# The first norms of batches 1 to 7 moved into attention's slots, attention weights loaded ahead of x

**Profiler page.** The page is one execution under the profiler, slowest core; times in us unless marked ns, Lnnn a source line. Parts: engine busy times, 40 slices in busy tenths (PEclk is TensorE's granted clock), DMA queues, the critical chain, the costliest instruction groups (busy, mean ns, idle before and its releaser), DMA issues.

```text
span 3020.5 us, 50514 instructions
## 1 busy us (share of the span) xinstructions
PE 2881.9 (95%) x20115; PEld 1591.2 (53%) x20115; DVE 1874.7 (62%) x3379; ACT 955.8 (32%) x1456; POOL 945.5 (31%) x703
## 2 busy tenths in 40 slices
PE   3799999999998899999999999999999999999999
PEld 2467777777777544444444444444444444444444
DVE  7666666666665766566566556656556655655565
ACT  2465666566566311111111111111111111111112
POOL 3376777677676213011111102201111110210120
PEclk8799999999999999999999999999999999999999
DMA  3333443343344200100100100100010010010002
GB/s 139 91 110 95 113 118 93 100 120 97 94 120 127 105 1 0 43 1 0 42 1 0 42 1 0 40 3 0 0 42 1 0 42 1 0 42 1 0 0 98
DMA packets 93179, 145.07 MB, mean 48 GB/s; under 512 B 6352, under 2 KB 54480, under 8 KB 92880
## 3 DMA queue, kind: packets, MB, share of 16 engines
q1 hardware_dynamic: 93008, 142.64, 15.3%
HBM read 100.67 MB, written 41.94 MB: 47 GB/s over the span
## 4 chain that ended last, share of the span: by engine, by line
PE 66%; DVE 1%; issue 0%; ACT 0%; DVEq 0%; ACTq 0%
PE bank L80 22%; PE bank L82 22%; PE bank L81 22%; DVE mid_hi L1412 0%; DVE x_all L1539 0%; DVE mid L1409 0%; PE bank L1335 0%; DVE mid_lo L1414 0%; ACT L1345 0%; DVEq L1214 0%; PE bank L1283 0%; ACT yT L1399 0%; DVE x_stats L1450 0%; DVE x_t L1446 0%; DVE mean_var L1457 0%
## 5 line engine op out<-in xcount | busy, mean ns | idle before, releaser
L1343 ACT ACTIVATE silu_t<-bank,g_unscale 128x512 f32<-128x512 f32 x512 | 352.1, 688 | 1629.3 <-PE bank L82 1629.3
L1409 DVE SCALAR_TENSOR_TENSOR mid<-bank,mid_scale,silu_t 128x512 f32<-128x512 f32 x512 | 384.2, 750 | 762.4 <-PE bank L82 762.4
L1131 POOL TENSOR_TENSOR p_lo<-p,p_hi 128x1280 f16<-128x1280 f32 x128 | 341.7, 2669 | 200.7 <-ACT p_hi L1033 200.2
L1414 DVE TENSOR_TENSOR mid_lo<-mid,mid_hi 128x512 f16<-128x512 f32 x512 | 384.1, 750 | 17.6
L80 PE MATMUL bank<-hT_hi,w_even 128*128 (+1 forms) x1024 | 388.1, 379 | 2.0 <-ACT silu_t L1347 1.9
L80 PE MATMUL bank<-hT_hi,w_odd 128*128 (+1 forms) x1024 | 388.1, 379 | 0.0
L81 PE MATMUL bank<-hT_lo,w_odd 128*128 (+1 forms) x1024 | 388.1, 379 | 0.0
L82 PE MATMUL bank<-hT_hi,w_odd 128*128 (+1 forms) x1024 | 388.1, 379 | 0.0
L81 PE MATMUL bank<-hT_lo,w_even 128*128 (+1 forms) x1024 | 388.1, 379 | 0.0
L82 PE MATMUL bank<-hT_hi,w_even 128*128 (+1 forms) x1024 | 388.1, 379 | 0.0
L1412 DVE CAST mid_hi<-mid 128x512 f16<-128x512 f32 x512 | 267.4, 522 | 17.6
(11 more groups left out here) (217 smaller groups left out, 5036.6 us busy)
## 6 DMA issues: line engine op xcount, KB each, us to landing
rows<-qk_split SPq DMA_DIRECT2D x64, 512.0 KB, 3.6
w_even<-rows SPq DMA_DIRECT2D x128, 256.0 KB, 4.4
w_even<-rows SPq DMA_DIRECT2D x128, 128.0 KB, 2.6
w_f<-wg SPq DMA_DIRECT2D x10, 1024.0 KB, 5.1
w_f<-wu SPq DMA_DIRECT2D x10, 1024.0 KB, 7.2
w_f<-wd SPq DMA_DIRECT2D x10, 1024.0 KB, 9.6
x_all<-x SPq DMA_DIRECT2D x8, 512.0 KB, 9.0
x_t<-x SPq DMA_DIRECT2D x8, 512.0 KB, 6.0
```

What stands on the lines that cost most here:

```text
L1131: nc.gpsimd.tensor_tensor(p_lo[:, h % 2, :], p32[:, h % 2, :], p_hi[:, h % 2, :], ALU.subtract).then_inc(p_lo_done, 1)
L1343: nc.scalar.activation(silu_t[:, j % RING], g_bank[j % 2][:], ACT.Silu, scale=g_unscale[:, p:p + 1]).then_inc(silu_done, 1)
L1409: nc.vector.scalar_tensor_tensor(mid32[:, j % 2], u_bank[j % 2][:], mid_scale[:, p:p + 1], silu_t[:, j % RING], ALU.mult, ALU.mult).then_i ...
L1414: nc.vector.tensor_tensor(mid_lo[:, j % RING], mid32[:, j % 2], mid_hi[:, j % RING], ALU.subtract).then_inc(mlo_done, 1)
```

**Old kernel.**

| what | value |
|---|---|
| time, median of 3 runs | 3023.54 us (3022.05 to 3023.8) |
| profiled execution | 3022.28 us |
| its span | 3020.5 us |
| TensorE (PE) busy | 2881.9 us, 95% of the span |
| VectorE (DVE), ScalarE (ACT), GpSimd (POOL) busy | 1874.7, 955.8, 945.5 us |
| chain that ended last | 66% on PE, L80 to L82 |
| L1131 POOL p_lo, x128 | 341.7 us busy |
| L824 DVE row_max, x512 | 227.2 us busy |

**Task.**

```python
mod = (silu(c) @ wmod).reshape(8, 6, 1, 256)
sa, ca, ga, sb, cb, gb = (mod[:, i] for i in range(6))
ga, gb = (sign(g) * max(abs(g), 0.25) for g in (ga, gb))
h = layernorm(x) * (1 + ca) + sa          # x: 8 batches x 512 rows x 256
x = x + ga * attention(h, wqkv, wo)       # 16 heads of 64, rotary, causal softmax
h = layernorm(x) * (1 + cb) + sb
x = x + gb * sum(silu(h @ wg[e]) * (h @ wu[e]) @ wd[e] for e in range(8))
```

**Change tried.** The setup norms batch 0 alone, loads wqkv in two halves behind batch 0's rows, and VectorE takes the low part of these weights over from GpSimd. Batches 1 to 7 are normed within attention by functions of their own, from a buffer `x_next` that holds one batch: statistics in slot 13 (VectorE), scale and shift in slot 13 (GpSimd), normalising in slot 14 (ScalarE), transposes in slot 15 (TensorE), modulation in slot 0 of the next batch (ScalarE) and the low part in slot 1 (VectorE). Batch b's slot 15 turns batch b + 2; batch 1 is turned in slot 3 of batch 0.

```diff
-                    for b in range(B):
-                        sp.dma_start(x_all[...], ...).then_inc(x_in[b // 4], 16)
-                    sp.dma_start(wqkv_f[:], wqkv).then_inc(p_w_in, 16)
+                    sp.dma_start(x_first[:], x_v[:, 0:TT, :]).then_inc(x_in, 16)
+                    for k in range(KC):
+                        sp.dma_start(wq(wqkv_f, k), wq(wqkv, k)).then_inc(wq_in[k], 16)
                     sp.dma_start(wo_f[:]...).then_inc(wo_in, 16)
+                    sp.dma_start(x_next[:], x_v[:, TT:2 * TT, :]).then_inc(next_in, 16)
...
-                    nc.gpsimd.tensor_scalar(wqkv_f[:], wqkv_f[:], alpha[:, 2:3], 1.0, ALU.mult, ALU.mult).then_inc(wq_scaled, 1)
-                    pool.wait_ge(wq_scaled, 1)
-                    nc.gpsimd.tensor_tensor(wqkv_lo..., wqkv_f[:], wqkv_hi..., ALU.subtract)
...
+                    weights_hi(0)
+                    act.wait_ge(tr_full, 1)
+                    act.wait_ge(ln_set, 2)
+                    for k in range(KC):
+                        last = nc.scalar.activation(h32[:, k], ln_bank[k][:], ACT.Identity, scale=ln_mul[:, 0, k, 0:1],
+                                                    bias=ln_add[:, 0, k, 0:1])
...
+                    nc.scalar.activation(flat(hT_hi[:, 0]), flat(h32[:]), ACT.Copy).then_inc(hhi_done, 1)
+                    weights_hi(1)
...
+                    weights_lo(0)
+                    dve.wait_ge(hhi_done, 1)
+                    nc.vector.tensor_tensor(flat(hT_lo[:, 0]), flat(h32[:]), flat(hT_hi[:, 0]), ALU.subtract)
+                    weights_lo(1)
...
-                    with dve.Fori(0, B // 2 - 1) as bb:
-                        for p in range(2):
-                            normalised(2 * bb + 2 + p, p)
-                            halves(2 * bb + p, p)
...
+            def entering(b, h, after):
+                at = H * b + h - after
+                if at == HG - 1:
+                    return 1
+                return at // H + 2 if at % H == H - 1 and 0 <= at // H <= B - 3 else 0
...
+                        if n >= G:
+                            pe.wait_ge(n_lo, b + 1)
...
+                    def turn_next(n, t):
+                        pe.wait_ge(n_xhat, n)
+                        pe.wait_ge(pair_free, t)
+                        for k in range(KC):
+                            for tt in range(TT):
+                                last = nc.tensor.transpose(pair[k][:, tt * P:(tt + 1) * P], xhat[:, tt, k * P:(k + 1) * P], ident32[:])
+                        last.then_inc(pair_full, 1)
...
+                            elif entering(b, h, 0):
+                                turn_next(entering(b, h, 0), turn(b, h))
...
+                            if entering(b, h, 2):
+                                next_lo(entering(b, h, 2))
+                            if entering(b, h, -2):
+                                next_statistics(entering(b, h, -2))
...
+                            n = entering(b, h, 1)
+                            if n:
+                                next_modulated(n, turn(*earlier(b, h, 1)), 6 if n == 1 else rope_no(b - 1, 5, K) + 1)
                             exponents(b, h)
                             probabilities_hi(b, h)
...
+                            if n:
+                                next_hi(n, turn(*earlier(b, h, 1)))
+                            if entering(b, h, -1):
+                                next_normalised(entering(b, h, -1))
...
+                            if entering(b, h, -2):
+                                next_deviations(entering(b, h, -2))
```

More of the change, by code:

```diff
@@ L110, in adaln_block_kernel @@
         xhat = sb(ctx, "xhat", [P, TT, C])
-        mean_var = sb(ctx, "mean_var", [P, TT * B, 2])
-        var_eps = sb(ctx, "var_eps", [P, TT * B])
-        rstd = sb(ctx, "rstd", [P, TT * B])
+        mean_var = sb(ctx, "mean_var", [P, TT, 2])
+        var_eps = sb(ctx, "var_eps", [P, TT])
+        rstd = sb(ctx, "rstd", [P, TT])
         shift = sb(ctx, "shift", [P, TT])
@@ L208, in adaln_block_kernel @@
         gate_rows = sb(attn, "gate_rows", [P, B, C])
+        x_next = sb(attn, "x_next", [P, TT, C])
+        n_stats = sb(attn, "n_stats", [P, TT, 6])
+        n_mean_var = sb(attn, "n_mean_var", [P, TT, 2])
+        n_var = sb(attn, "n_var", [P, TT])
+        n_rstd = sb(attn, "n_rstd", [P, TT])
+        n_shift = sb(attn, "n_shift", [P, TT])
         cos_t = sb(attn, "cos_t", [P, S])
@@ L220, in adaln_block_kernel @@
         with ExitStack() as st:
[L221 to L224, removed]
+            h32 = sb(st, "h32", [P, KC, S])
+            ln_bank = (bank[6], bank[7])
+            x_first = sb(st, "x_first", [P, TT, C])
             wqkv_f = sb(st, "wqkv_f", [P, KC * G * 6 * P])
@@ L229, in adaln_block_kernel @@
             c_silu = sb(st, "c_silu", [P, KC, B])
-            stats = sb(st, "stats", [P, B * TT, 6])
             one_c = sb(st, "one_c", [P, 2, KC, B])
-            amax = sb(st, "amax", [P, 6])
-            amax_all = sb(st, "amax_all", [P, 6])
+            amax = sb(st, "amax", [P, 7])
+            amax_all = sb(st, "amax_all", [P, 7])
             bound = sb(st, "bound", [P, 4])
@@ L240, in adaln_block_kernel, with wq @@
             consts = [0]
-            x_in = (sem(st, "x_in_first"), sem(st, "x_in_second"))
-            p_w_in, wo_in, c_in, table_in = (sem(st, n) for n in ("w_in", "wo_in", "c_in", "table_in"))
-            gate_done, rows_full, wq_scaled = (sem(st, n) for n in ("gate_done", "rows_full", "wq_scaled"))
+            WQ = G * 6 * P
+            def wq(w, k):
+                return w[:, k * WQ:(k + 1) * WQ] if len(w.shape) == 2 else w[:, k].rearrange("p g n -> p (g n)")
+            x_in, next_in = sem(st, "x_in_first"), sem(st, "x_in_next")
+            wq_in = (sem(st, "wq_in_first"), sem(st, "wq_in_second"))
+            wo_in, c_in, table_in = (sem(st, n) for n in ("wo_in", "c_in", "table_in"))
+            gate_done, rows_full = (sem(st, n) for n in ("gate_done", "rows_full"))
             silu_done, mod_full, p_amax_done, p_amax_reduced, chain, bn_done = (
@@ L248, in adaln_block_kernel @@
                 sem(st, n) for n in ("var_done", "rstd_done", "alpha_done", "wq_hi_done", "wo_hi_done"))
-            const_pool, xhat_done, tr_full, h32_done, hhi_done, hlo_done = (
-                sem(st, n) for n in ("const_pool", "xhat_done", "tr_full", "h32_done", "hhi_done", "hlo_done"))
+            const_pool, ln_set, xhat_done, tr_full, h32_done, hhi_done = (
+                sem(st, n) for n in ("const_pool", "ln_set", "xhat_done", "tr_full", "h32_done", "hhi_done"))
             with nc.Block() as block:
@@ L254, in _ @@
                 def _(sp):
+                    x_v = x.rearrange("(n p) c -> p n c", p=P)
                     sp.dma_start(c_f[:], cT).then_inc(c_in, 16)
                     sp.dma_start(wmod_f[:], wmod.rearrange("(k p) n -> p k n", p=P)).then_inc(c_in, 16)
-                    for b in range(B):
-                        sp.dma_start(x_all[:, b * TT:(b + 1) * TT, :],
-                                     x.rearrange("(n p) c -> p n c", p=P)[:, b * TT:(b + 1) * TT, :]).then_inc(x_in[b // 4], 16)
-                    sp.dma_start(wqkv_f[:], wqkv).then_inc(p_w_in, 16)
+                    sp.dma_start(x_first[:], x_v[:, 0:TT, :]).then_inc(x_in, 16)
+                    for k in range(KC):
+                        sp.dma_start(wq(wqkv_f, k), wq(wqkv, k)).then_inc(wq_in[k], 16)
                     sp.dma_start(wo_f[:].rearrange("p (c n) -> p c n", n=C),
                                  wo.rearrange("(c p) n -> p c n", p=P)).then_inc(wo_in, 16)
+                    sp.dma_start(x_next[:], x_v[:, TT:2 * TT, :]).then_inc(next_in, 16)
                     sp.dma_start(cos_t[:], cosT).then_inc(table_in, 16)
@@ L265, in _ @@
                     sp.wait_ge(table_in, 32)
+                    sp.wait_ge(next_in, 16)
                 @block.gpsimd
@@ L278, in _ @@
                                                  compare_op=ALU.not_equal, fill=1.0, base=0, channel_multiplier=1))
+                    link(nc.gpsimd.memset(neg_half[:], -0.5))
                     link(nc.gpsimd.memset(ident_bf[:], 0.0))
@@ L295, in _ @@
                                                  base=0, channel_multiplier=1))
-                    link(nc.gpsimd.memset(neg_half[:], -0.5))
                     consts[0] = step[0]
                     pool.wait_ge(var_done, 1)
-                    nc.gpsimd.tensor_tensor(rstd[:], var_eps[:], neg_half[:], ALU.pow).then_inc(rstd_done, 1)
-                    pool.wait_ge(p_amax_done, 6)
+                    nc.gpsimd.tensor_tensor(n_rstd[:], n_var[:], neg_half[:, 0:TT], ALU.pow).then_inc(rstd_done, 1)
+                    pool.wait_ge(p_amax_done, 7)
                     nc.gpsimd.partition_all_reduce(amax_all[:], amax[:], P, bass.bass_isa.ReduceOp.max).then_inc(p_amax_reduced, 1)
-                    pool.wait_ge(p_alpha_done, 1)
-                    pool.wait_ge(wq_hi_done, 1)
```

(162 more changed lines are left out.)

**Outcome.** Change in run time: -0.64%.

| | before | after |
|---|---|---|
| time, median | 3023.67 us (3022.05 to 3024.42, 4 runs) | 3003.27 us (3002.14 to 3008.16, 4 runs) |
| profiled execution, span | 3022.28, 3020.5 us | 3002.14, 3000.3 us |
| first projection starts | 87.99 us | 41.75 us |
| first head's scores to last head's scores | 872.0 us | 898.1 us |
| TensorE busy within these | 818.7 us | 829.3 us |

The ratio is 0.9936, 95% interval 0.9919 to 0.9954: about 20 us faster. The first projection comes 46.2 us earlier, and attention gives 26.0 us back. The other parts are small: 1.2 us gained between the first projection and the first scores, 1.3 us lost behind attention in the profiled runs.

The account below looks back on a forecast made before the run. The prediction took TensorE to bound the kernel from its first projection on. It summed 3023.5 - 44 (setup) + 10 (attention) = 2989.5 us, said 2990 us, between 2977 and 3004.

Parts of the forecast that it names:

- The setup saves 44 us: Setup ahead of attention: first projection near 44 us instead of 87.99, with the scale near 29.5 us; 44 us saved.
- Whatever advances the first projection moves the end: Whole kernel: TensorE bounds from its first projection, so shifting that moves the end equally if attention and experts keep pace.
- The transposes are mostly hidden: Attention: TensorE's 1.04 us of transposes, seven times, go into slots without a projection, where it waited 21.8 us for context rows.
- Attention loses 1.5 us on each of seven batches, 10 us in all: Attention: ScalarE's and VectorE's added work in nearly full slots delays exponents and row maxima; 1.5 us a batch, 10 us.
- The strongest way to the other side, a whole slot of 6.5 us per insertion: Attention: late exponents stop TensorE a whole round trip, 7 x 6.5 = 46 us, about 3025 us; chance of slower 0.03.

**Why the prediction was right in direction and put the gain too high.**

The forecast was 2990 us: 44 us off the setup, 10 us given back in attention. Measured were 3003.27 us, a gain of 20 us instead of 33.

The main cause: the work ahead of attention, for which TensorE only waits, fell from 88.0 to 41.8 us, but 26.0 of these 46.2 us went back into attention. Of the 26.0, VectorE's moved work makes 22.5 us, and the larger part of that is one overlap: the low-part passes (the subtraction that makes `hT_lo`) run beside a GpSimd pass that holds them up, 3.66 us each instead of 1.23. With that GpSimd pass cut to two columns in the seven slots, and all else kept, the kernel took 2989.9 us, 13.4 less, and attention 14.2 less.

- *The setup saves 44 us*: right, 46.2 us. The scale came at 27.7 us (29.5 said), the first projection at 41.75 (44 said). VectorE's halves of the low weights took 3.42 us each (3.2 said; three times the 1.23 us that the forecast names would be 3.7). With seven unread batches of x loaded ahead of the weights again, the first projection came 10.9 us later and the kernel took 3014.57 us; so the order of the loads carries a quarter of the saving. The rest was not taken apart by a run; the largest piece that the traces show is the split of wo, 13.97 us beside GpSimd's weight split and 2.35 us without it, on a VectorE that in the kernel before stood for at most 0.3 us at a time between 45.8 and 82.7 us.
- *Whatever advances the first projection moves the end*: held. With the extra loads the projection came 10.9 us later and the kernel took 11.3 us longer. With VectorE's moved work left out, the kernel took 2982.5 us, 39.7 us under the kernel before (3022.25 us beside it).
- *The transposes are mostly hidden*: right. The slot that takes their 1.04 us lasts 5.78 us before and after.
- *Attention loses 1.5 us on each of seven batches, 10 us in all*: this is the step that failed. It lost 26.0 us, 3.7 a batch. The forecast gave VectorE about 2.9 us of work a batch, in which the low-part pass has room only at the 1.23 us that it took in the setup, where GpSimd stood still, and it looked for the cost in late exponents and row maxima. VectorE's busy time within attention rose by 4.9 us a batch (568.8 to 603.2 us), and TensorE's waits for the low part of the context, which stands behind the pass in VectorE's order, from 11.9 to 33.3 us. In attention the same pass took 3.66 us in all seven batches, since it starts just behind GpSimd's 2.62 us pass over the probabilities. With that GpSimd pass cut short, the unchanged low-part pass took 1.23 us and the slot behind it went back from 8.52 to 6.32 us: this overlap alone is 13 of the kernel's microseconds. With the low-part pass itself cut to two columns, it still took 2.60 us, and the kernel 3000.4 us: what costs is the wait, not the work. The forecast had named such an overlap in the setup (the split of wo) and did not carry it over to attention.
- The statistics of the moved batches on VectorE are the smaller part: without them the kernel took 2997.6 us, 5.7 less, and attention 7.4 less. They stand behind a low-part pass of the second norm that was already stalling TensorE.
- What the forecast should have read was in the trace of the kernel before. That kernel makes the second norm's low part in attention with the same operation, and its rows (ns, min/median/max) say:

```profile
L900 DVE TENSOR_TENSOR hT_lo<-rot_part,hT_hi x7: 1212/3653/3662, 317.5 to 981.0; 128x1024 f16<-128x1024 f32 x7
```

  Five of the seven start 0.04 us behind GpSimd's pass and take 3.65 to 3.66 us. The other two start 0.24 us ahead of it and take 1.21 us, and then it is GpSimd's pass that is long, 3.46 us instead of 2.62. The first of these two:

```profile
317.47 1.21 DVE L900 TENSOR_TENSOR hT_lo<-rot_part,hT_hi 128x1024 f16<-128x1024 f32 x1
317.70 3.46 POOL L1131 TENSOR_TENSOR p_lo<-p,p_hi 128x1280 f16<-128x1280 f32 x1 [2.96 <-ACT p_hi L1033]
```

  A slot behind a held pass took 8.5 or 10.2 us there, the slot behind this free one 6.3, as slots without a pass. Seven more held passes at 2.2 to 3.9 us, and a delay of about 1.4 us by each statistics (the wait in slot 14 fell from 3.56 to 2.13 us without them), make 25 to 37 us; 26.0 were measured.
- *The strongest way to the other side, a whole slot of 6.5 us per insertion*: did not come; the largest rise of a slot is 3.9 us.

The Trainium skill has the rule, in "SBUF — State Buffer", sections "Who interferes with whom" and "Summary: rules for kernel authors": a VectorE instruction with two inputs in SBUF contends with a GpSimd instruction that reads SBUF, and the one that comes second is blocked until the first has finished. The traces agree: 3.66 us against 1.23 for the same pass, and 2.60 us for two columns, behind GpSimd's pass; and 3.46 us against 2.62 for GpSimd's pass behind VectorE's.

**What to carry to other kernels.**

Price an operation that is moved by its rows in the stage it moves to, beside the neighbours it will have there, not by its rows in the stage it leaves. A VectorE pass that reads two tiles in SBUF and falls on a long GpSimd pass showed here as a longer operation (3.66 us instead of 1.23), not as idle time; compare the least and the median duration of one line to find it. Look also at which of the two starts first: 0.24 us ahead of GpSimd's pass, the same pass took 1.21 us and the slot behind it kept its 6.3 us. That suggests moving the pass ahead, which no run tried. In a stage where TensorE is nearly full, look behind each insertion for the operation that frees a bank: here a 2.4 us delay passed through four rotation products and came out as a 1.9 us stall.

**What the runs showed that was not expected.**

A VectorE operation on two columns took 2.60 us, longer than the 1.23 us that 1,024 columns took when GpSimd was free.

A pass that reads a single tile of that size can be long beside GpSimd too. In the setup of the kernel before, one normalising pass of 256 columns took 5.42 us while GpSimd scaled the weights; three of them took 1.05 us later. No run tested this one.

```profile
47.50 5.86 POOL L307 TENSOR_SCALAR wqkv_f<-wqkv_f,alpha 128x6144 f32<-128x6144 f32 x1 [7.97 <-ACT w_f L318]
48.08 5.42 DVE L452 TENSOR_SCALAR xhat_two<-x_all,mean_var,rstd 128x256 f32<-128x256 f32 x1
...
67.32 1.05 DVE L452 TENSOR_SCALAR xhat_two<-x_all,mean_var,rstd 128x256 f32 x3
```

A stall costs more than itself when the clock falls behind it. In batch 0, slot 6 the wait was 1.91 us and the slot grew by 3.94; in batches 1 to 6, slot 2 the same wait cost 2.25 us. Behind a 3.56 us wait the matmuls of the changed kernel run at the lower clock level (1.2 GHz, granted clock half), 0.43 us apart, and are back at 0.22 us apart by 399.7 us:

```profile
395.49 0.34 PE L660 MATMUL bank<-w_even 128*128 128x384 f16 x1 [3.56 <-DVE ctx_lo L874]
...
396.41 0.63 PE L80 MATMUL bank<-hT_hi,w_f 128*128 128x512 f16 x1
396.83 0.63 PE L81 MATMUL bank<-hT_lo,w_f 128*128 128x512 f16 x1
...
399.71 0.38 PE L82 MATMUL bank<-hT_hi,w_f 128*128 128x512 f16 x1
399.92 0.38 PE L80 MATMUL bank<-hT_hi,w_f 128*128 128x512 f16 x1
```

Within attention, its two ends aside, the granted clock fell three times before the change and five times after it (at 116, 396, 512, 628 and 744 us). When one stall was taken away, a drop sometimes appeared at another stall of unchanged length, and gave part of the gain back (2.9 us with GpSimd's pass cut short, 5.5 us with the low-part pass cut to two columns).
